# Seven tables looked up at the head instead of eight, with the embedding split moved to steps 17 to 22

**Trace summary.** The page is one execution under the profiler, slowest core; times in us unless marked ns, Lnnn a source line. Parts: engine busy times, 40 slices in busy tenths (PEclk is TensorE's granted clock), DMA queues, the critical chain, the costliest instruction groups (busy, mean ns, idle before and its releaser), DMA issues.

```text
span 838.6 us, 19157 instructions
## 1 busy us (share of the span) xinstructions
PE 779.1 (93%) x6156; PEld 663.8 (79%) x6156; DVE 685.0 (82%) x1143; ACT 607.0 (72%) x1124; POOL 507.6 (61%) x500
## 2 busy tenths in 40 slices
PE   4276879999999999999999999999999999999998
PEld 3175658888888888888979797978888888888876
DVE  6397899898989898988888888888888888888343
ACT  2136678787777878787878787878787878776464
POOL 6777877767776767676767676767676760000000
PEclk9678899999999999999999999999999999999999
DMA  4563112121211111112111111212121211014210
GB/s 110 154 173 88 26 22 35 22 37 22 30 27 29 27 28 27 29 27 30 28 30 28 29 28 24 34 22 35 20 37 20 36 20 25 15 25 129 93 46 1
DMA packets 109757, 34.90 MB, mean 42 GB/s; under 512 B 86193, under 2 KB 106009, under 8 KB 109589
## 3 DMA queue, kind: packets, MB, share of 16 engines
q1 hardware_dynamic: 93852, 30.38, 15.5%
q0 software_dynamic: 15872, 4.09, 6.2%
HBM read 19.42 MB, written 4.76 MB: 29 GB/s over the span
## 4 chain that ended last, share of the span: by engine, by line
PE 68%; DVE 15%; issue 7%; ACT 4%; SPq 3%; DMA 3%; DVEq 1%; ACTq 0%
PE p_x L501 8%; PE p_x L502 8%; PE p_x L503 8%; PE p_z L550 6%; PE p_sum L486 5%; PE p_sum L488 5%; PE p_g L540 4%; PE p_g L541 3%; PE p_g L542 3%; PE p_z L554 3%; DVE sq_lo L1032 3%; DVE g L1041 3%; DVE sq_hi L1022 3%; PE p_xt L525 2%; DVE hot L956 2%
## 5 line engine op out<-in xcount | busy, mean ns | idle before, releaser
L460 POOL DMA_INDIRECT emb<-in_tbl,ids x496 | 507.4, 1023 | 181.9 <-issue 147.2
L749 ACT ACTIVATE sq<-p_sum 128x512 f32<-128x512 f32 (+1 forms) x448 | 272.1, 615 | 32.0 <-PE p_sum L488 30.2
L1032 DVE TENSOR_TENSOR sq_lo<-sq,sq_hi 128x512 fp32r<-128x512 f32 x384 | 263.5, 697 | 37.4 <-ACT sq L749 28.3
L501 PE MATMUL p_x<-sq_hi,v_hi 128*128 128x512 f32 x384 | 181.9, 474 | 4.4 <-DVE sq_lo L1032 4.4
L1022 DVE CAST sq_hi<-sq 128x512 fp32r<-128x512 f32 (+1 forms) x256 | 120.5, 471 | 40.4 <-ACT sq L749 38.1
L748 ACT ACTIVATE sq_hi<-p_sum 128x512 fp32r<-128x512 f32 x192 | 119.1, 620 | 46.9 <-PE p_sum L488 46.8
L503 PE MATMUL p_x<-sq_lo,v_hi 128*128 128x512 f32 x384 | 151.7, 395 | 0.0
L502 PE MATMUL p_x<-sq_hi,v_lo 128*128 128x512 f32 x384 | 151.5, 395 | 0.0
L783 ACT CAST g<-p_g 128x640 fp32r<-128x640 f32 x128 | 90.9, 710 | 55.3 <-PE p_g L542 55.3
L486 PE MATMUL p_sum<-emb_t,sel 117*128 117x256 bf16 x448 | 127.1, 284 | 1.7 <-DVE emb_t L1051 0.9
L554 PE MATMUL p_z<-g,w 128*128 128x128 f32 x624 | 126.4, 261 | 0.0
(11 more groups left out here) (134 smaller groups left out, 1090.0 us busy)
## 6 DMA issues: line engine op xcount, KB each, us to landing
bd<-en SPq DMA_DIRECT2D x512, 19.5 KB
emb<-in_tbl,ids POOLq DMA_INDIRECT x496
ids_h<-ids_dram SPq DMA_DIRECT2D x7, 500.0 KB
r_w<-in_w1t SPq DMA_DIRECT2D x1, 2496.0 KB, 17.5
z_dram<-g SPq DMA_DIRECT2D x32, 64.0 KB, 1.8
small_dram<-found SPq DMA_DIRECT2D x1, 1536.0 KB, 6.5
rows<-small_dram SPq DMA_DIRECT2D x15, 96.0 KB
z_dram<-z_sb SPq DMA_DIRECT2D x16, 64.0 KB, 1.6
```

Source lines behind the costliest of these rows:

```text
L460: nc.gpsimd.indirect_dma_start(out=emb[s][:, f, :], out_offset=None, in_=tables[f], in_offset=bass.IndirectOffsetOnAxis(ap=ids_sb[s][:, f: ...
L501: nc.tensor.matmul(p_x1[:, :], v_hi[:, k, :], sq_hi[slot][:, :], start=(k == 0), stop=False)
L749: nc.scalar.activation(sq[slot][0:rows, :], p_sum[step % 2][0:rows, :], ACT.Square).then_inc(sq_done, 1)
L1032: nc.vector.tensor_tensor(sq_lo[slot][:, :], sq[slot][:, :], sq_hi[slot][:, :], ALU.subtract).then_inc(lo_done, 1)
```

**Starting point.**

| what | value |
|---|---|
| median of three runs | 839.43 us |
| profiled execution: its time, and the span of its trace | 840.38 us, 838.6 us |
| TensorE busy | 779.1 us (93%) |
| VectorE busy | 685.0 us (82%) |
| ScalarE busy | 607.0 us (72%) |
| GpSimd busy | 507.6 us (61%), 496 gathers |
| TensorE busy in 20 to 40 us; 40 to 60; 300 to 400 | 3.30 of 20 us; 16.08 of 20; 98.61 of 100 |
| granted TensorE clock in 20 to 40 us; 80 to 100; from 100 us on | 0.63; 0.75; 1.00 |
| a square on ScalarE (L749); a low part on VectorE (L1032) | 615 ns x448; 697 ns x384 |
| second split copy on ScalarE (L762) | 0.62 us |

**Task.**

```python
e = jnp.stack([tbl_0[ids[:, 0]], ..., tbl_38[ids[:, 38]]], axis=1)      # 2048 x 39 x 16
x = e                                                                    # CIN, for W in (W0, W1):
inter = (x[:, :, None, :] * e[:, None, :, :]).reshape(B, last * F, D)
x = jnp.einsum('bid,hi->bhd', inter, W)                                  # 2048 x 128 x 16
outs.append(x.sum(axis=-1))
h = jnp.concatenate([*outs, dense_ctx], axis=1)                          # 2048 x 272
h = jnp.maximum(h @ W_top1 + b_top1, 0.0)                                # 512
h = jnp.maximum(h @ W_top2 + b_top2, 0.0)                                # 256
y = h @ W_top3
```

**Patch.** Table 32 goes from the tables looked up at the head to those that are gathered: 7 and 32 instead of 8 and 31. The spread ids are loaded to 128 partitions instead of 125. At the head ScalarE copies out three tables' rows before it waits for the constants, the first split is interleaved with the last look-ups, and the cast of w1 goes, in three pieces, into tile 0. In the tiles the four split operations move from steps 16, 17, 19, 20 to steps 17, 19, 21, 22; the natural copies from the second step of a chunk, ahead of its squares, to the first step, behind them; the ids of a gather are loaded a chunk earlier.

```diff
-SMALL = (15, 19, 20, 22, 24, 30, 31, 32)
+SMALL = (15, 19, 20, 22, 24, 30, 31)
...
-        PARTS_AT = (2 * KT + 2, 2 * KT + 3, 2 * KT + 5, 2 * KT + 6)
+        PARTS_AT = (2 * KT + 3, 2 * KT + 5, 3 * KT, 3 * KT + 1)
         ET_MM = (3 * KT + 1, 3 * KT + 2)
...
-                sp.dma_start(ids_h[f % ID_BUFFERS][:, :], ids_dram[f:f + 1, :].broadcast_to([ROWS, BATCH])).then_inc(ids_spread[f % ID_BUFFERS], 16)
+                sp.dma_start(ids_h[f % ID_BUFFERS][:, :], ids_dram[f:f + 1, :].broadcast_to([128, BATCH])).then_inc(ids_spread[f % ID_BUFFERS], 16)
...
             load_small((None, 1), 1)
+            load_ids((None, 2), 0, GATHERED)
...
-                    if c == 0 and more:
-
-                        load_ids((t[0], t[1] + 2), s, pair_cnt(t, GATHERED, GATHERED))
+                    if c == CHUNKS - 1 and more_ids:
+
+                        u = (t[0], t[1] + 1)
+                        load_ids((t[0], t[1] + 3), 1 - s, pair_cnt(u, GATHERED, GATHERED))
...
-                    if c == 1 and not first:
+                    if c == 2 and not first:
 
                         save_z1(before(t), 1 - s)
...
                 pe.wait_ge(parts_b, cnt(t, 2, 2))
+                pe.wait_ge(small_set, cnt(t, 1, 1))
...
-            def split(t, s, n, small):
+            def rows_split(t, s, n):
 
                 if n == 0:
                     act.wait_ge(emb_in[s], pair_cnt(t, GATHERED, GATHERED))
                     ge(act, et_mm, cnt(t, ROUNDS))
                     nc.scalar.copy(parts[:, :, 0, 0:NL], emb_by_dim(s)).then_inc(parts_a, 1)
-
-                    ge(act, rows_in[s], pair_cnt(t, 16, 16 * s))
-                    nc.scalar.copy(parts[:, :, :, NL:FIELDS], small.rearrange("p f a d -> p d a f"))
                 if n == 2:
                     act.wait_ge(parts_b, cnt(t, 2, 1))
                     nc.scalar.copy(parts[:, :, 1, 0:NL], resid[:, :, 0:NL]).then_inc(parts_a, 1)
 
+            def small_parts(t, s, small):
+
+                ge(act, rows_in[s], pair_cnt(t, 16, 16 * s))
+                nc.scalar.copy(parts[:, :, :, NL:FIELDS], small.rearrange("p f a d -> p d a f")).then_inc(small_set, 1)
+
+            def w1_first(n):
+
+                js = slice(n * FIELDS // 3, (n + 1) * FIELDS // 3)
+                act.wait_ge(w1_in, 16)
+                nc.scalar.copy(w1[:, js, 0:HID], r_w1[:, js, :]).then_inc(w1_high, 1)
...
-                    if k == 1:
-                        act.wait_ge(en_mm, cnt(t, CHUNKS, c + 1))
-
-                        if not (first and c < 2):
-                            act.wait_ge(bd_in[c % 2], cnt(t, 2 * 128, 128 * (c // 2)))
-                        nc.scalar.copy(en[c % 2][:, 0, :, :], en_bank()).then_inc(en_h, 1)
                     if step == ET_OUT[0] and not last:
                         transposed_a((t[0], t[1] + 1), 1 - s)
                     if step + AHEAD < STEPS:
                         square(t, step + AHEAD)
                     elif not last:
                         square((t[0], t[1] + 1), step + AHEAD - STEPS)
+                    if k == 0:
+                        act.wait_ge(en_mm, cnt(t, CHUNKS, c + 1))
+
+                        if not (first and c < 2):
+                            act.wait_ge(bd_in[c % 2], cnt(t, 2 * 128, 128 * (c // 2)))
+                        nc.scalar.copy(en[c % 2][:, 0, :, :], en_bank()).then_inc(en_h, 1)
                     for n in (0, 2):
                         if step == PARTS_AT[n] and not last:
-                            split((t[0], t[1] + 1), 1 - s, n, rows[1 - s][:, :, :, :])
+                            rows_split((t[0], t[1] + 1), 1 - s, n)
+                            if n == 0:
+                                small_parts((t[0], t[1] + 1), 1 - s, rows[1 - s][:, :, :, :])
+                    if first and k == 3 and c < 3:
+                        w1_first(c)
...
+            for f in range(3):
+                found_parts(f)
             act.wait_ge(consts_in, 16 * 9)
             nc.scalar.copy(sel[:, :, :], r_sel[:, :, :]).then_inc(prep_a, 1)
-            found_parts(0)
             nc.scalar.copy(bd[0][:, :, :, :, :], r_diag[:, :, None, :, :].broadcast_to([128, 2, NT, EIGHT, GJ])).then_inc(prep_a, 1)
-            found_parts(1)
+            found_parts(3)
             nc.scalar.copy(bd[1][:, :, :, :, :], r_diag[:, :, None, :, :].broadcast_to([128, 2, NT, EIGHT, GJ])).then_inc(prep_a, 1)
-            found_parts(2)
+            found_parts(4)
             nc.scalar.copy(sum3[:, :], r_sum3[:, :]).then_inc(prep_a, 1)
             nc.scalar.copy(ident_b[:, :], ident[:, :]).then_inc(prep_a, 1)
-            for f in range(3, NS - 2):
+            for f in range(5, NS - 2):
                 found_parts(f)
-            act.wait_ge(w1_in, 16)
-            nc.scalar.copy(w1[:, :, 0:HID], r_w1[:, :, :]).then_inc(w1_high, 1)
+            rows_split((None, 0), 0, 0)
             found_parts(NS - 2)
+            rows_split((None, 0), 0, 2)
...
             act.wait_ge(found_out, 2 * NS - 1)
-            split((None, 0), 0, 0, found[:, 0, :, :, :])
-            split((None, 0), 0, 2, None)
+            small_parts((None, 0), 0, found[:, 0, :, :, :])
...
             for f in range(1, NS):
+                if f == NS - 1:
+                    split_rest((None, 0), 0, 1)
                 one_hot(f, range(PER))
+                if f == NS - 1:
+                    split_rest((None, 0), 0, 3)
                 if f == NS - 3:
                     weights_0()
             weights_1()
...
             def natural_low(t, c):
 
                 dve.wait_ge(en_h, cnt(t, CHUNKS, c + 1))
+
+                ge(dve, g_mm, cnt(t, 2 * CHUNKS, 2 * (c - 1)))
                 nc.vector.tensor_tensor(en[c % 2][:, 1, :, :], en_bank(), en[c % 2][:, 0, :, :], ALU.subtract).then_inc(en_l, 1)
...
-                    if k == 1:
-                        natural_low(t, c)
...
                         high((t[0], t[1] + 1), step + AHEAD - STEPS)
                         low((t[0], t[1] + 1), step + AHEAD - STEPS)
+                    if k == 0:
+                        natural_low(t, c)
                     for n in (1, 3):
                         if step == PARTS_AT[n] and not last:
                             split_rest((t[0], t[1] + 1), 1 - s, n)
```

More of the change, by code:

```diff
@@ L102, in cin_tower_kernel @@
         with ExitStack() as room:
-            ids_h = [sb(f"ids_h{n}", [ROWS, BATCH], f16, room) for n in range(3)]
+            ids_h = [sb(f"ids_h{n}", [128, BATCH], f16, room) for n in range(3)]
         emb_t.append(sb("emb_t0", [PARTS, TILE // EIGHT, DIM, EIGHT], bf16))
@@ L153, in cin_tower_kernel @@
             r_tot = sb("r_tot", [FIELDS, HID], fp32, room)
-            ids_h += [sb(f"ids_h{n}", [ROWS, BATCH], f16, room) for n in range(3, ID_BUFFERS)]
+            ids_h += [sb(f"ids_h{n}", [128, BATCH], f16, room) for n in range(3, ID_BUFFERS)]
         with ExitStack() as room:
@@ L192, in cin_tower_kernel @@
         raw_in, tab_in, consts_in, w1_in = sem("raw_in"), sem("tab_in"), sem("consts_in"), sem("w1_in")
-        half_swap, v_fixed, v_high = (sem(n) for n in ("half_swap", "v_fixed", "v_high"))
+        half_swap, v_fixed, v_high, small_set = (sem(n) for n in ("half_swap", "v_fixed", "v_high", "small_set"))
         top_in, y_out = sem("top_in"), sem("y_out")
@@ L374, in load_block, with tile @@
                     sp.dma_start(dst, src).then_inc(block_in[s], 16)
-            def tile(t, s, more, first=False, last=False):
+            def tile(t, s, more, more_ids=True, first=False, last=False):
                 for c in range(CHUNKS):
@@ L413, in _ @@
                 tile((i, 2), 0, more=True)
-            tile((None, TILES - 3), 1, more=True)
-            tile((None, TILES - 2), 0, more=False)
-            tile((None, TILES - 1), 1, more=False, last=True)
+            tile((None, TILES - 3), 1, more=True, more_ids=False)
+            tile((None, TILES - 2), 0, more=False, more_ids=False)
+            tile((None, TILES - 1), 1, more=False, more_ids=False, last=True)
             sp.wait_ge(z2_mm, TILES - 1)
@@ L835, in _ @@
                 act.wait_ge(spread_mm, n + 1)
-                nc.scalar.copy(ids_h[0][:, n * 512:(n + 1) * 512], p_sum[n % 2][0:ROWS, :]).then_inc(spread_out, 1)
+                nc.scalar.copy(ids_h[0][0:ROWS, n * 512:(n + 1) * 512], p_sum[n % 2][0:ROWS, :]).then_inc(spread_out, 1)
             act.wait_ge(tab_in, 16 * NS)
@@ L955, in one_hot @@
                     ge(dve, hot_used, n - RING + 1)
-                    nc.vector.tensor_scalar(hot[n % RING][:, :], ids_h[f % ID_BUFFERS][:, :], r_iota[:, c:c + 1], None,
+                    nc.vector.tensor_scalar(hot[n % RING][:, :], ids_h[f % ID_BUFFERS][0:ROWS, :], r_iota[:, c:c + 1], None,
                                             ALU.is_equal).then_inc(hot_made, 1)
@@ L983, in w1_rest, with split_rest @@
                 js = slice(n * FIELDS // 3, (n + 1) * FIELDS // 3)
-                dve.wait_ge(w1_high, 1)
+                dve.wait_ge(w1_high, n + 1)
```

(10 more changed lines are left out.)

**After the run.** Slower: a run takes 0.74% more time than it did.

The changed kernel takes 845.57 us (median; 845.16 to 846.68) against 839.6 us: a ratio of 1.0074, with a 95% interval of 1.0057 to 1.0091. It is slower, by 0.7%. The profiled executions have spans of 843.4 us and 838.6 us.

A forecast was written before the change was run, and what follows sets the result against it. TensorE was taken to bound the steady state, ScalarE's wait for the last constant the head. 839.4 - 20 (head) + 1.5 (casts) + 15 (later split) = 835.9 us, taken down to 835 us, between 823 and 847.

The forecast's parts named there:

- the later split: In every tile: last subtraction ends near 464.0 us against transposes at 462.99, about 1 us more a tile, 15 us over 15.
- the first tile: In tile 0: the casts of w1 that ScalarE now makes there give back about 1.5 us.
- The head: Before the first transposes: three tables' copies ahead of the constants' wait bring the transposes near 56 us, about 20 us sooner.
- a warmer TensorE clock: At the head of tile 0: a warmer clock takes the sum of 835.9 us down to 835 us.
- The natural copies: In steady state: the low natural copy ends TensorE's 0.68 us gap before step 22's transposes; no term in the sum.
- The other outcome: Whole kernel: 1.5 us wait a tile, only 14 us head gain from late ids or constants: 849 us; slower given 0.30.

**Why the prediction was right or wrong.**

The forecast was 835 us, faster; the kernel took 845.57 us, slower than the 839.6 us before, still inside the range of 823 to 847 us. The main cause of the slowdown is the later split: with the four split operations alone put back to their early steps the changed kernel took 822.4 us, 23.2 us less, and with them alone moved later in the old kernel it took 850.85 us, 10.8 us more. That cost the forecast had counted, with 15 us. What it had wrong is the first tile, and a part of the tiles' length that it put at nothing.

**The head: the size right, the reason not shown.** The forecast was that the copies of found rows ahead of the wait for constants, one table fewer and the earlier first split bring the first transposes about 20 us forward. They came at 57.58 us instead of 76.63 us: 19.05 us. Two things that it did not name went into this. The constants were there at 24.41 us instead of 37.79 us, so ScalarE's wait for them would have ended 13.4 us sooner in any order of the copies. And ScalarE then stood 6.96 us at the first tile's gathers, with VectorE 3.25 us behind it. No run separates the new order of the copies from the faster loads, so that the figure came out is in part luck.

**The later split: the mechanism right, its wait sized about right.** The forecast put the last subtraction of the split behind the low part of step 25 and TensorE about 1 us later at its transposes, 15 us in all. In the trace ScalarE makes the natural copy (0.30 us), the split's second copy (0.66 us), the copy of g (0.71 us) and then the two squares of step 25 (0.63 us each); VectorE's low part and the subtraction follow, and TensorE waits 1.55 us where it waited 0.68 us: 0.87 us more, about 12 us over 14 tiles. The Trainium skill, page "PSUM — Partial Sum Buffer", section "Engine vs sequencer instructions", says of the other engines that "ScalarE/VectorE/GpSimdE queues are strict FIFO"; the trace agrees, the operations named run one behind the other in their written order. With the early split put back TensorE waited for nothing there, and a tile took 42.74 us. So in the changed kernel the late split costs the whole 1.55 us a tile, the old 0.68 us included, and in the old kernel only what it adds to that (1.44 us instead of 0.68 us). This goes with the 23.2 us and the 10.8 us above.

**The first tile: the step that failed.** The forecast gave back 1.5 us there, for the casts of w1, and took the head's gain as kept otherwise. It said nothing of GpSimd and did not ask when the second tile's gathers end. They did not come sooner, but later: GpSimd issues them from the start without a pause, 1.02 us on the mean and a gap of 0.30 us each, the change makes them 64 instead of 62, and the last one was done at 92.07 us instead of 85.21 us. The first tile, now begun 19 us sooner, met their end: ScalarE waited 7.52 us, until 93.49 us, and TensorE 7.98 us behind it. The first tile took 49.07 us instead of 42.37 us, 6.7 us more. With eight of the second tile's gathers replaced by plain reads that wait went, the first tile took 41.64 us and the kernel 840.16 us, 5.4 us less than the changed kernel. So the term of 1.5 us stood for the wrong thing: the cost was the wait for the gathers. What the casts cost was not measured alone; with them in it the first tile was still 0.7 us shorter than before.

The forecast also took off 0.9 us for a warmer TensorE clock at the head of the first tile. It did come: the granted clock was 0.66 and 1.00 in the first and the second 10 us from the first transposes on, and 0.50 and 0.84 before. But behind the stop of 7.98 us it was 0.50, the lower of its two levels (1.2 GHz), from 97.9 to 102.0 us; with the plain reads, where TensorE did not stop, it was 1.00, the higher level (2.4 GHz), from 89.0 to 96.5 us.

**The natural copies: left out of the sum.** With them alone put back the time was 845.5 us, no change, so for this kernel that was right. Their place may pay where the split is early: the changed kernel with the early split no longer has the old wait of 0.68 us for them. No run put them back there, so this is not shown.

**The sum.** Forecast -20 + 1.5 + 15 = -3.5 us; in the traces -19.05 + 6.7 + 17.5 - 0.3 = +4.8 us. Of the 8.3 us between them 5.2 us are the first tile, 2.5 us the 14 tiles behind it and 0.95 us the head. In the 14 tiles the distance grew from 43.05 to 44.30 us, by 1.25 us. The split's wait is 0.87 us of it, 12 us where the forecast had 15; the other 0.4 us a tile, about 5 us, the forecast had put at nothing. With the first tile as forecast the sum would have come to -0.4 us, no change; it takes both to make the kernel slower. The other outcome that the forecast named, 849 us and slower, had the direction and one of its reasons, a larger wait per tile, but not the gathers: it put the lost gain into late ids or constants, and neither was late.

**Open.** Apart from its wait at the transposes, a tile of the changed kernel is about 0.3 us longer than one of the old kernel, on the mean of eleven tiles in mid-run: 44.40 - 1.55 = 42.85 us from one start of the transposes to the next, against 43.19 - 0.68 = 42.51 us. It stays with the early split (42.86 us, no wait) and with the natural copies put back (44.40 - 1.55 = 42.85 us), and is absent with the late split alone in the old kernel (43.96 - 1.45 = 42.51 us). So neither the split nor the natural copies make it. It lies in TensorE's own sequence of 306 matmuls a tile: from start to start the 24 products of low parts take 5.92 us instead of 5.72, and the 78 with w1 9.05 us instead of 8.93. The cause stays open; no run was made for it.

**What to carry to other kernels.**

Count how far an operation may be moved later on the engine that makes it, not in its reader's steps. VectorE works three steps ahead of TensorE's products here, but not ahead of the transposes: a subtraction written in the transposes' own step stood behind that step's new squares and cost 1.55 us a tile, and two steps earlier it cost nothing. The step between was not tried. When a stage is brought forward, list what the next stage reads and when each producer ends at its own pace; a producer that runs from the start without pause, like these gathers, does not move with it and turns a part of the gain into a wait (7.5 of 19 us). Judge such a bundle by undoing its parts: the one line that moves the split cost 23.2 us, more than the 17.6 us that the others gained together.

**What the runs showed of the hardware that was not expected.**

The plain transfers of the head went much faster. Issuing the nine constants took from 11.21 to 29.93 us before, with single issues of 4.12 us and, for two tiny ones together, 6.47 us; after, it took from 11.30 to 15.94 us, and their last arrival fell from 37.79 to 24.41 us. Timelines of the transfers issued by SyncE, before and after:

```profile
11.21 4.12 SPq L342 DMA_DIRECT2D r_sel<-in_c_sel  x1
...
22.43 6.47 SPq L342 DMA_DIRECT2D b_sb<-in_b  x2
28.94 0.99 SPq L342 DMA_DIRECT2D top_sb<-in_top  x1
```

```profile
11.30 0.57 SPq L342 DMA_DIRECT2D r_sel<-in_c_sel  x1
...
14.38 1.03 SPq L342 DMA_DIRECT2D b_sb<-in_b  x2
15.46 0.48 SPq L342 DMA_DIRECT2D top_sb<-in_top  x1
```
